# Linear attention inside a fused kernel: the order of ratio matmuls and block transposes

**Trace summary.** How to read it: one execution, slowest core, us unless ns; L and a number is a source line. 1 busy time by engine, 2 the same in 40 slices (tenths; PEclk the granted TensorE clock), 3 DMA queues, 4 the chain that set the end, 5 groups by cost and what they waited for, 6 DMA issues and landing times.

```text
span 1109.9 us, 18997 instructions
## 1 busy us (share of the span) xinstructions
PE 750.7 (68%) x5716; PEld 538.8 (49%) x5716; DVE 665.2 (60%) x1926; ACT 461.4 (42%) x1036; POOL 525.8 (47%) x622
## 2 busy tenths in 40 slices
PE   3526989660678864699975027749995565799756
PEld 3424777440345553477764014426662552567433
DVE  3595878444476346587853446656654766566344
ACT  4435766330544322476543033435542443355211
POOL 2645777507764000577760777126446611442270
PEclk9999999985798885699997558869998665999879
DMA  6424997943222000398685344104422211343241
GB/s 206 145 84 131 299 289 200 115 116 104 81 74 64 19 20 19 91 289 227 202 139 114 96 122 124 40 28 144 122 75 76 87 53 41 88 118 107 71 143 53
DMA packets 78014, 128.14 MB, mean 115 GB/s; under 512 B 11552, under 2 KB 55008, under 8 KB 77920
## 3 DMA queue, kind: packets, MB, share of 16 engines
q0 software_dynamic: 22176, 60.58, 23.1%
q1 hardware_dynamic: 55744, 66.34, 17.9%
HBM read 81.00 MB, written 45.88 MB: 114 GB/s over the span
## 4 chain that ended last, share of the span: by engine, by line
PE 41%; DVE 20%; DMA 13%; POOL 10%; issue 8%; ACT 7%; DVEq 0%; SPq 0%; ACTq 0%; POOLq 0%
DMA ytab_dram<-work 8%; POOL ring L1786 8%; PE h_ps L625 3%; PE gu_ps L613 3%; PE gu_ps L615 3%; PE gu_ps L614 3%; DMA ring<-rows_dram,x_idx 3%; PE xt_ps L579 3%; DVE work L1295 3%; PE y_ps L644 3%; PE xt_ps L459 2%; PE gu_ps L433 2%; PE y_ps L646 2%; PE y_ps L645 2%; ACT xn L916 2%
## 5 line engine op out<-in xcount | busy, mean ns | idle before, releaser
L1786 POOL DMA_INDIRECT ring<-rows_dram,x_idx x270 | 266.0, 985 | 244.7 <-DVE x_idx L1304 112.6
L1786 POOL DMA_INDIRECT ring<-ytab_dram,y_idx x192 | 185.5, 966 | 174.6 <-issue 78.6
L459 PE MATMUL xt_ps<-ident,xn 128*128 128x128 f32 x128 | 31.1, 391 | 144.4 <-ACT xn L916 114.9
L1418 DVE SCALAR_TENSOR_TENSOR x<-ring,wk,x 128x256 f32<-128x256 f32 x192 | 84.8, 480 | 61.6 <-DMA ring<-ytab_dram,y_idx 61.4
L1358 DVE TENSOR_TENSOR work<-xt_ps,work 128x512 f16<-128x512 f32 (+1 forms) x174 | 98.9, 569 | 37.9 <-ACT work L983 37.4
L1376 DVE TENSOR_TENSOR work<-h_ps,work 96x256 f16<-96x256 f32 (+1 forms) x174 | 72.6, 417 | 67.8 <-ACT work L1001 67.6
L579 PE MATMUL xt_ps<-ident,ring 128*128 128x128 f32 x540 | 95.4, 285 | 21.2 <-DMA ring<-rows_dram,x_idx 19.5
L916 ACT ACTIVATE xn<-x,shift,rstd 128x256 f32<-128x256 f32 x96 | 49.6, 589 | 136.7 <-POOL shift L1781 136.7
L983 ACT ACTIVATE work<-xt_ps 128x512 f16<-128x512 f32 (+1 forms) x174 | 87.2, 502 | 44.5 <-PE xt_ps L579 36.6
L613 PE MATMUL gu_ps<-w_hi,work 128*128 (+1 forms) x384 | 97.5, 254 | 0.0
L614 PE MATMUL gu_ps<-w_hi,work 128*128 (+1 forms) x384 | 97.2, 253 | 0.0
(11 more groups left out here) (289 smaller groups left out, 1965.5 us busy)
## 6 DMA issues: line engine op xcount, KB each, us to landing
ytab_dram<-work SPq DMA_DIRECT2D x96, 256.0 KB
work<-w_dram SPq DMA_DIRECT2D x32, 320.0 KB, 3.3
ytab_dram<-work SPq DMA_DIRECT2D x78, 128.0 KB
rows_dram<-xn SPq DMA_DIRECT2D x16, 512.0 KB, 3.1
work<-late_dram SPq DMA_DIRECT2D x16, 304.0 KB, 5.1
ring<-rows_dram,x_idx POOLq DMA_INDIRECT x270, 3.9
ring<-ytab_dram,y_idx POOLq DMA_INDIRECT x192, 2.8
x<-x_dram SPq DMA_DIRECT2D x4, 512.0 KB, 6.9
```

Of the source, the lines that this page charges most:

```text
L459: last = pe.transpose(xt_ps[0][:, o:o + P], xn[:, i % 2, 2 * h + t, hc * P:(hc + 1) * P], ident[:, :])
L1418: v.scalar_tensor_tensor(xs, ring[:, g % RING, :], wk[:, b * TPB + t, j:j + 1], xs, ALU.mult, ALU.add).then_inc(y_added, 1)
L1786: pool.indirect_dma_start(ring[:, n % RING, :], None, table, bass.IndirectOffsetOnAxis(idx, 0)).then_inc(landed[n % RING], 16)
```

**Timings so far.**

- median of 3 runs: 1112.88 us (1110.95 to 1113.89)
- the profiled execution: 1111.74 us, span 1109.9 us
- PE busy: 750.7 us, 68%
- DVE busy: 665.2 us, 60%
- ACT busy: 461.4 us, 42%
- POOL busy: 525.8 us, 47%
- chain that ended last: PE 41%, DVE 20%, DMA 13%, POOL 10%, issue 8%, ACT 7%
- mean granted TensorE clock: 0.857 of full

**Task.**

```python
x = x + 0.5 * ffn0(layernorm(x))
x = x + attn(layernorm(x))          # here
x = x + 0.5 * ffn0(layernorm(x))
...
q = _heads(h @ q_w.T + q_b); k = _heads(h @ k_w.T + k_b); v = _heads(h @ v_w.T + v_b)
qp = elu(q) + 1.0
kp = elu(k) + 1.0
kv = einsum('bhsd,bhse->bhde', kp, v)
z = einsum('bhsd,bhd->bhs', qp, kp.sum(axis=2))[..., None]
attn = einsum('bhsd,bhde->bhse', qp, kv) / (z + EPS)
out = attn.transpose(0, 2, 1, 3).reshape(b, s, HID) @ o_w.T + o_b
```

**Patch.** On TensorE, `ratios(b)` is issued ahead of `turn_block(1, b + 1)` in the three passes of the loop. On VectorE, `ratios` takes a list of tiles: tiles 0 and 1 are divided ahead of `turned_lo(1, b + 1)`, the lower halves of the transposed block, and tiles 2 and 3 behind it. The last block, outside the loop, keeps its order.

```diff
@@ -826,8 +826,8 @@
             project_q(0)
             for b in range(NBLK - 1):
                 sums(b)
+                ratios(b)
                 turn_block(1, b + 1, chosen(2, b - 2) if b > 1 else turned(1, b))
-                ratios(b)
                 project_kv(b + 1, (0, 1))
                 turn_ratios(b, (0, 1, 2, 3))
                 project_kv(b + 1, (2, 3))
@@ -1483,8 +1483,8 @@
 
             RATIO = (up_ps[0], up_ps[1], y_ps[0], y_ps[1])
 
-            def ratios(b):
-                for t in range(TPB):
+            def ratios(b, ts):
+                for t in ts:
                     n = TPB * b + t
                     ps = RATIO[t][:, 0:2 * (P + GH)].rearrange("p (g n) -> p g n", g=2)
                     v.wait_ge(ratio_ps, n + 1)
@@ -1562,8 +1562,9 @@
                 sums(b)
                 if b + 2 < NBLK:
                     combine(0, b + 2, 0, 4)
+                ratios(b, (0, 1))
                 turned_lo(1, b + 1)
-                ratios(b)
+                ratios(b, (2, 3))
                 kv_done(b + 1, (0, 1))
                 if b + 2 < NBLK:
                     combine(0, b + 2, 4, 10)
@@ -1580,7 +1581,7 @@
                     first_keys(2, b - 1)
             b = NBLK - 1
             sums(b)
-            ratios(b)
+            ratios(b, (0, 1, 2, 3))
             choose(2, b - 1)
             v.wait_ge(o_ps_done, b + 1)
             add_y(b, 1.0, x_done[1])
```

**Estimate beforehand.** TensorE was taken to bound the attention stage; 5 us of later projection starts over three blocks plus 3 us of low clock made 8 us slower. Predicted 1120.5 us, 8 times in 10 between 1115.5 and 1125.0; chance of slower 0.86.

**Outcome.** Run time went up by 0.7%.

| | before | new order |
|---|---|---|
| median | 1111.91 us (4 runs, 1109.47 to 1113.89) | 1121.64 us (4 runs, 1119.39 to 1124.01) |
| ratio to before | | 1.007, 95% interval 1.0045 to 1.0094 |
| span of the profiled execution | 1109.9 us | 1120.6 us |
| PE busy | 750.7 us | 760.6 us |
| mean granted clock | 0.857 | 0.849 |

What follows compares the result with a forecast made beforehand.

Steps and rivals of the forecast that it cites:

- What bounds the stage: Attention stage, from a block's sums to its key/value projection: TensorE bounds it, no other engine's spare work hides a delay.
- The two round trips stand exposed: Transposes behind the ratios: each half takes 1.09 us plus 1.51 us of idle, so 2.6 us, or 5.1 us for both.
- The ratios take 3.7 us at half clock: Ratio matmuls, moved ahead of the transposes: about 3.7 us at granted clock 0.50, added before both halves in each block.
- The clock costs 1 us a pass: Key/value projection: begins slow in all blocks after two idle stretches, estimated at 1 us each, 3 us in all.
- VectorE's earlier tiles give nothing back: Tiles 0 and 1: no gain, as TensorE turns them only behind half the projection and tile 2 still waits for that.
- The way to end not slower: Ratios fill the first two blocks' waits, clock rises: about 1.5 us lost, 1114.5 us; chances 0.03 faster, 0.11 within 0.3%.

**Why the prediction was right in its total and wrong in its terms.**

The forecast was 1120.5 us, 8 us slower; measured was 1121.64 us, 9.7 us slower. It made up the 8 us from 5 us for exposed round trips (TensorE waiting while ScalarE and VectorE split the transposed halves) and 3 us for TensorE's clock. The attention loop, where the change lies, grew by 6.5 us, from 99.67 to 106.14 us, and two causes share this. With the ratio matmuls gone from behind the transposes, nothing covers the second round trip: at nearly full clock that costs 4.0 us. And the low clock, which cost the old order 6.0 us, costs the new one 8.5 us, 2.5 us more, because it now falls on the key/value projection, which starts at half clock in all three passes, and less on the ratios.

These numbers come from filler: extra matmuls in TensorE's waits, whose results are overwritten, with the order of the work left as it was. With filler the new order's loop fell from 106.14 to 97.63 us, and its kernel was back at the time of the kernel before (ratio 1.000, 0.9974 to 1.0026). With filler the old order's loop fell from 99.67 to 93.66 us. By pass the order cost 1.0, -0.1 and 3.1 us between the two filled kernels, some 0.4 us of it still clock, where the forecast had 1.2, 0.3 and 3.5 us for the same. Each kernel was traced once.

Both causes were forecast. The steps by which the forecast reached their sizes did not all hold:

- **What bounds the stage.** Forecast: TensorE, with nothing to hide a delay. Right: the loop from the first sums to those of the last block grew by 6.5 us, and the last transposes behind it were still 7.0 us later, beyond the 1.5 us by which the stage had begun later.
- **The two round trips stand exposed.** Forecast: 2.6 us a half, twice, ahead of the projection. Right in kind: TensorE waits 1.50 us for the lower half of the first transposes and 1.42 us for that of the second. A half took 2.6 us in the first two passes and 2.1 us in the third, where the clock was full over both transposes. TensorE's waits grew by 3.2 us in all.
- **The ratios take 3.7 us at half clock.** Here the sum failed. They took 2.4, 2.5 and 1.9 us, as they began at full clock: the granted clock was 0.80 over those of the first pass, where it had been 0.50 behind the transposes. Together they took 6.9 us instead of 10.4. In the third pass 3.7 us was too much even for the kernel before, where they took 2.85 us at 0.68. The 3.5 us gained here stand against the 3.2 us more of waiting. The start of the projection therefore moved by 0.0, -0.8 and +1.4 us against the start of its pass, 0.6 us in all, not by 1.2, 0.3 and 3.5 us, 5 us in all; 0.4 us of the +1.4 are sums that ran slower (3.22 instead of 2.80 us).
- **The clock costs 1 us a pass.** As a price of the projection alone, this was too small by half. The first two projection tiles took 5.2, 5.1 and 6.1 us at 0.60, 0.61 and 0.51 of the clock, before 3.3, 3.7 and 3.3 us at 1.00, 0.88 and 1.00. Up to the third tile this cost 1.9, 1.4 and 2.8 us, 6.1 us in all. As a price of the clock in the whole loop it was nearly right: the 3.5 us that the ratios gained come off, which leaves 2.6 us, close to the 2.5 us by the filled kernels.
- **The two errors have one source and cancelled.** By place the terms were 0.6 + 6.1 us against 5 + 3 us. The forecast left the low clock on the ratios and added 3 us of it to the projection; in truth it moved from one to the other.
- **The total was partly luck.** The loop gave 6.5 of the 9.7 us. The rest arose outside it, where the forecast has no term.
- **VectorE's earlier tiles give nothing back.** Right: with TensorE's order changed alone the loop took 105.87 us, and the kernel 1.0101 of the time before (1.0043 to 1.016).
- **The way to end not slower.** The forecast's rival had the clock rise during the ratios, so that transposes and projection ran faster. In truth it was already up when they began; it fell during them in the first two passes and behind them in the third, and the projection ran slower.

Which wait brings the clock down: filling only the one between sums and ratios (3.8, 2.8 and 1.0 us) kept the clock at 1.00 over ratios, transposes and projection of the first pass and gave 8.1 of the 8.5 us, with the waits of 1.5 and 1.4 us left open. For the third pass, where the filled wait is the shortest of the three, one trace does not settle it. The old order had that wait too, in the first two passes (4.2 and 2.3 us), and its clock fell as well; but there the transposes and ratios lay behind it and absorbed the low clock, and the projection began at full clock in the first pass and at 0.88 over its first two tiles in the second. The Trainium skill, "TensorE: Matmul & The Clock Gate", section "HAM oscillation — how this bites in real kernels", has the gate throttle over a wait between groups of matmuls, so that the next group starts cold. This trace agrees that the clock falls on such a wait, but not on the start: the ratios behind the wait of 3.8 us began at 1.00 (302 to 303 us), and the clock was at 0.50 only from 304 us on, over the transposes.

What stays open: the two traces part by 10.7 us, 6.5 us of them in the loop and 1.5 us ahead of it, where the change touches nothing. That 1.5 us is of the size of the variation between traces: the loop began between 293.6 and 296.3 us in the six traces, which run the same program up to there. Of the rest, 0.5 us arose just behind the loop and 2.2 us in later layers. The change does not touch those either, and with one trace of each I can't tell it from variation between runs: in the series of the experiments the kernel before alone ran from 1112.5 to 1125.5 us.

**What to carry to other kernels.**

Before moving work into or out of a wait of TensorE, ask two things. The first is what the work covers where it stands: work that covers a round trip to two other engines should stay behind it (4.0 us here). The second is which matmuls will stand behind the longest wait, as they can pay for the low clock. In this kernel it cost less on the short transposes and ratios than on the long projection; no other kernel was tried. A duration read from one position at half clock is not the duration in another; take the granted clock beside every row, and price each moved term at both levels. And when a change costs time by a lower clock, fill the waits of both kernels, not of the new one alone: only the pair tells what the clock adds to the change.

**What the runs showed of the hardware.**

- The fall of the clock can follow its wait with a delay, and then meets whatever runs. In the new order, after a wait of 3.8 us, the ratios began at 1.00, and the transposes behind them ran at 0.50 (1.06 us a half against 0.60 us at 1.00).
- With that wait filled by matmuls whose results are overwritten, 4.08 us with only 1.23 us of transposes in them passed at 1.00 throughout.
- Filler that held the clock in the loop (0.95 of full against 0.86 in the new order, 0.97 against 0.89 in the old) did not hold it behind: in all three filled kernels the clock fell in the output projection of the last block, which ran at 1.00 and took 5.1 us in the kernel before. It was 0.52 with the new order filled (9.1 us), 0.50 with only its first wait filled (9.1 us) and 0.59 with the old order filled (8.2 us). A local gain from filler must be checked over the stages that follow.
